# State-space stage: the second operand of the masked running sums moves from VectorE to GpSimd, and the decay products are taken in another order

## The chip, the cores and the metric

One core of a Trainium2 chip. The metric is the device time of one launch in microseconds, the median of three runs. The engines: PE (TensorE), DVE (VectorE), ACT (ScalarE), POOL (GpSimd), SP (SyncE), each with its own in-order instruction stream; streams wait for each other by semaphores.

## The reference

A two-layer block on 4096 tokens of width 128. The kernel runs one stage after another: mixture of experts, state-space layer, mixture of experts, FP4 feed-forward, attention, FP4 feed-forward. The change is in the state-space layer, which for 16 sequences of 256 tokens and 8 heads computes

```
logA = softplus(dt) * A                              # per token and head
lcs  = cumsum(logA)                                  # running sum over tokens
M    = where(tril, exp(lcs[l] - lcs[s]), 0)          # decay from token s to token l
G    = einsum(C, B);   y = einsum(G * M, x) + D * x
out  = residual + rms(y * silu(z)) @ W_out.T
```

The kernel handles a whole sequence of 256 tokens at once, so that the reference's scan over chunks of 64 becomes one masked product.

## The kernel before

A batch is one sequence: two token blocks (0 and 1) of 128. `ssm_layer` writes the stream of each engine by hand as a loop over batches. In the pass of batch b each engine mixes batch b (C·B products, masks, mixing), finishes batch b-1 (gating, output projection) and prepares b+1 (projections, convolution, decay), b+2 and b+3 (normalisation).

The decay M is made on PE. For the exponents lcs[l] - lcs[s] the log decay `a` of a token and head is split into a high and a low part, `ah` and `al` (L1385, L1386 in `log_decay`). Each is multiplied by the triangle `upto`, which gives 128 x 8 x 128 values per token block: `auh` is made by DVE (`a_upto`, L1391), `aul` by POOL (`a_upto_lo`, L1508), two instructions each per batch, of 1024 columns. PE then forms the exponents in `exponents` (L1133 to L1140): six groups per batch, half 0 and 1 (four heads each) times kind 0 (block 0 to 0), 1 (block 0 to 1) and 2 (block 1 to 1). Kind 0 needs only block 0 of `auh` and `aul`, kinds 1 and 2 only block 1 (kind 1 also adds `ah` and `al` of block 0). The groups alternate between two PSUM banks `d_ps`; ACT takes the exponential of each into `w` (`weights`, L1271) and so frees the bank.

The order of PE's stream in a pass (`batch` of the tensor engine), as far as it matters: the first C·B pair and mix_quad of b-1; projections x and bc0; the second C·B pair; project_out of b-1; projection bc1; **decay groups (0,0), (0,1), (0,2), (1,0)**; the third C·B pair (`cb_pair(b, u, 2)`, "cb2"); mix_quad(b, 0); projection bc2; **decay groups (1,1), (1,2)**; projection bc3; the fourth C·B pair; the transposes of x; projection z; dt. ACT's stream copies each B/C projection out and takes the exponentials in the same places.

`cb_pair` for pair p waits until the masks of pair p-1 are done (`q.gm_ready`), since both use the same two banks `g_ps`; mix_quad(b, 0) needs the masks of pairs 0 and 1. DVE's stream in a pass: mask pair 0, gate_y of b-1, `log_decay`, **`a_upto` for blocks 0 and 1**, bc_lo 0, convolve taps 3 and 2 (two tensor_scalar L1322, two scalar_tensor_tensor L1325), mask pair 1 (L1400), output variance, centring, taps 1 and 0, bc_lo 1, the scaled output, mask pair 2 and so on. The POOL stream: `a_upto_lo`, root_out (for the scaled output), squares and roots of b+3.

```
pe.wait_ge(q.auh_ready, 2 * b + 2)      # ahead of the first decay group: both blocks of
pe.wait_ge(q.aul_ready, 2 * b + 2)      # both products
```

Of the kernel before, what the change touches and what calls it, by code (L numbers as in the profile page):

```python
# [15 lines left out]
FP32 = mybir.dt.float32  # L16
# [3 lines left out]
ALU = mybir.AluOpType  # L20
# [4 lines left out]
P = 128  # L25
# [834 lines left out]
HEADS, STATE, TAPS = 8, 64, 4  # L860
# [7 lines left out]
PAIR_ROWS = [INNER, 0] + [2 * INNER + i * 2 * P for i in range(4)]  # L868
W_SPAN = 3 * P
MASKED = -32768.0  # L870


def ssm_place(nc, k):
# [138 lines left out]
def ssm_layer(nc, k):  # L1012
    m = k.ssm
    with ExitStack() as ctx:
# [7 lines left out]
        ah, al = sb("ah", [P, BLK, HEADS], FP32R), sb("al", [P, BLK, HEADS], FP32R)  # L1022
# [16 lines left out]
        q = Names()  # L1039
        sems = semaphores(nc, "ssm")  # L1040
# [3 lines left out]
        q.hth_ready, q.htl_ready, q.xpad_ready = sems("hth_ready htl_ready xpad_ready")  # L1044
        q.x_psum, q.z_psum, q.bc_psum = sems("x_psum z_psum bc_psum")
        q.dt_psum, q.v_ready, q.av_ready, q.ev_ready, q.ln_ready = sems("dt_psum v_ready av_ready ev_ready ln_ready")
        q.dt_own, q.a_ready, q.auh_ready, q.aul_ready, q.conv_own = sems("dt_own a_ready auh_ready aul_ready conv_own")
        q.cv_ready, q.xs_ready, q.zs_ready, q.bch_ready = sems("cv_ready xs_ready zs_ready bch_ready")
        q.bcl_ready, q.xst_psum, q.xtok_ready = sems("bcl_ready xst_psum xtok_ready")
        q.d_psum, q.w_ready, q.g_psum, q.gm_ready = sems("d_psum w_ready g_psum gm_ready")  # L1050
# [14 lines left out]
        with nc.Block() as block:  # L1065
            @block.tensor
            def _(pe):
# [51 lines left out]
                            last = nc.tensor.transpose(misc[:, at:at + P], xs[:, u, c, t * P:(t + 1) * P], k.ident[:, :])  # L1119
                    last.then_inc(q.xst_psum, 1)  # L1120

                def exponents(b, half, kinds):
                    if half == 0 and 0 in kinds:
                        pe.wait_ge(q.auh_ready, 2 * b + 2)
                        pe.wait_ge(q.aul_ready, 2 * b + 2)
                    over = [P, 4, P]
                    for kind in kinds:
                        j = 3 * half + kind
                        hh = slice(4 * half, 4 * half + 4)
                        blk, left = ((0, m.later), (1, m.ones_r), (1, m.later))[kind]  # L1130
                        out = d_ps[:, j % 2, :]
                        pe.wait_ge(q.w_ready, 6 * b + j + 1)
                        nc.tensor.matmul(out, left[:, :], auh[:, blk, hh, :], start=True, stop=False)  # L1133
                        nc.tensor.matmul(out, left[:, :], aul[:, blk, hh, :], start=False, stop=False)
                        if kind == 1:
                            nc.tensor.matmul(out, m.later[:, :], ah[:, 0, hh].unsqueeze(2).broadcast_to(over), start=False, stop=False)
                            last = nc.tensor.matmul(out, m.later[:, :], al[:, 0, hh].unsqueeze(2).broadcast_to(over),
                                                    start=False, stop=True)
                        else:
                            last = nc.tensor.matmul(out, m.ident_r[:, :], m.masked[:, :].unsqueeze(1).broadcast_to(over),  # L1140
                                                    start=False, stop=True)
                        last.then_inc(q.d_psum, 1)
# [42 lines left out]
                def batch(b, u, mixes=True, gates=True, ahead=3):  # L1185
                    if mixes:
                        cb_pair(b, u, 0)
                    if gates:
                        mix_quad(b - 1, 1 - u, 1)
                    if ahead >= 1:  # L1190
                        project_x(b + 1, 1 - u)
                        project_bc(b + 1, 1 - u, 0)
                    if mixes:
                        cb_pair(b, u, 1)
                    if gates:
                        pe.wait_ge(q.xtok_ready, b + 1)
                        project_out(b - 1)
                    if ahead >= 1:
                        project_bc(b + 1, 1 - u, 1)
                        exponents(b + 1, 0, (0, 1, 2))  # L1200
                        exponents(b + 1, 1, (0,))
                    if mixes:
                        cb_pair(b, u, 2)
                        mix_quad(b, u, 0)
                    if ahead >= 1:
                        project_bc(b + 1, 1 - u, 2)
                        exponents(b + 1, 1, (1, 2))
                        project_bc(b + 1, 1 - u, 3)
                    if mixes:
                        cb_pair(b, u, 3)  # L1210
                    if ahead >= 1:
                        transpose_xs(b + 1, 1 - u, gates)
                    if ahead >= 2:
                        transpose_h(b + 2)
                    if ahead >= 1:
                        project_z(b + 1, 1 - u)
                    if ahead >= 2:
                        project_dt(b + 2, u)
# [8 lines left out]
            def _(act):  # L1227
# [33 lines left out]
                    nc.scalar.activation(xtok[:, u, :, :], misc[:, :].rearrange("p (b c) -> p b c", c=INNER), ACT.Copy)\  # L1261
                        .then_inc(q.xtok_ready, 1)

                def weights(b, u, half, kinds):

                    act.wait_ge(q.y_psum, 8 * b)
                    for kind in kinds:
                        j = 3 * half + kind
                        act.wait_ge(q.d_psum, 6 * b + j + 1)
                        bank = d_ps[:, j % 2, :].rearrange("p (h l) -> p h l", l=P)  # L1270
                        nc.scalar.activation(w[:, u, 4 * half:4 * half + 4, kind * P:(kind + 1) * P], bank, ACT.Exp).then_inc(q.w_ready, 1)  # L1271
# [5 lines left out]
                def batch(b, u, mixes=True, gates=True, ahead=3):  # L1277
                    if ahead >= 1:
                        nc.scalar.preload_act_table(ACT.Exp)
                        x_pad(b + 1)  # L1280
                        bc_hi(b + 1, 1 - u, 0)
                    if gates:
                        square_y(b - 1)
                    if ahead >= 1:
                        bc_hi(b + 1, 1 - u, 1)
                        weights(b + 1, 1 - u, 0, (0, 1, 2))
                        weights(b + 1, 1 - u, 1, (0,))
                        bc_hi(b + 1, 1 - u, 2)
                        weights(b + 1, 1 - u, 1, (1, 2))
                        bc_hi(b + 1, 1 - u, 3)  # L1290
                        x_silu(b + 1, 1 - u)
                        x_tokens(b + 1, 1 - u)
                    if ahead >= 2:
                        ht_hi(b + 2, u)
                    if ahead >= 1:
                        z_silu(b + 1, 1 - u)
                    if ahead >= 2:
                        nc.scalar.preload_act_table(ACT.Exp)
                        softplus(b + 2)
# [7 lines left out]
            def _(dve):  # L1307
# [77 lines left out]
                    ch.link(nc.vector.tensor_copy(ah[:, :, :], a[:, :, :]))  # L1385
                    nc.vector.tensor_tensor(al[:, :, :], a[:, :, :], ah[:, :, :].bitcast(FP32), ALU.subtract).then_inc(q.a_ready, 1)  # L1386

                def a_upto(b, t):

                    dve.wait_ge(q.d_psum, 6 * b)  # L1390
                    nc.vector.tensor_tensor(auh[:, t, :, :], m.upto[:, :].unsqueeze(1).broadcast_to([P, HEADS, P]),  # L1391
                                            ah[:, t, :].bitcast(FP32).unsqueeze(2).broadcast_to([P, HEADS, P]), ALU.mult)\
                        .then_inc(q.auh_ready, 1)

                def masked_pair(b, u, p):
                    if p % 2 == 0:
                        dve.wait_ge(q.w_ready, 2 + 6 * b + (3 if p < 2 else 6))
                    dve.wait_ge(q.g_psum, 8 * b + 2 * p + 2)
                    for h in (2 * p, 2 * p + 1):
                        nc.vector.tensor_tensor(w[:, u, h, :], g_ps[:, h % 2, 0:W_SPAN], w[:, u, h, :], ALU.mult)\  # L1400
                            .then_inc(q.gm_ready, 1)
# [23 lines left out]
                def batch(b, u, mixes=True, gates=True, ahead=3):  # L1425
# [3 lines left out]
                        gate_y(b - 1, 1 - u)  # L1429
                    if ahead >= 1:  # L1430
                        log_decay(b + 1)
                        a_upto(b + 1, 0)
                        a_upto(b + 1, 1)
                        bc_lo(b + 1, 1 - u, 0)
                        convolve(b + 1, (3, 2))
                    if mixes:
# [45 lines left out]
            def _(pool):  # L1482
# [18 lines left out]
                    pool.wait_ge(q.var2_ready, b + 1)  # L1501
                    power(r2, var2).then_inc(q.r2_ready, 1)

                def a_upto_lo(b):
                    pool.wait_ge(q.a_ready, b + 1)
                    pool.wait_ge(q.d_psum, 6 * b)
                    for t in range(BLK):
                        nc.gpsimd.tensor_tensor(aul[:, t, :, :], m.upto[:, :].unsqueeze(1).broadcast_to([P, HEADS, P]),  # L1508
                                                al[:, t, :].bitcast(FP32).unsqueeze(2).broadcast_to([P, HEADS, P]), ALU.mult)\
                            .then_inc(q.aul_ready, 1)  # L1510

                def root_out(b):
                    pool.wait_ge(q.ovar_ready, b + 1)
# [1 line left out]

                def batch(b, u, mixes=True, gates=True, ahead=3):
                    if ahead >= 1:
                        a_upto_lo(b + 1)
                    if gates:
                        root_out(b - 1)  # L1520
                    if ahead >= 3:
                        squares(b + 3)
                        root(b + 3)
                        squares2(b + 3)
                        root2(b + 3)
# [776 lines left out]
```

## Time and profile before

| | |
|---|---|
| three runs | 1841.59, 1846.75, 1848.34 us, median 1846.75 |
| profiled execution | 1846.75 us, its span 1845.0 us |
| busy over the span | PE 1207.7, DVE 1273.7, ACT 789.9, POOL 941.3 us |
| state-space stage | its 32 POOL products of the running sums start between 376.4 and 783.6 us of the span |
| one batch in it | 27.8 and 26.7 us in the two shown below |
| `aul` products (POOL, L1508) | 32, mean 2809 ns, 89.3 us in all |
| `auh` products (DVE, L1391) | 32, mean 2068 ns, 64.8 us in all |

In the rows below a start is in microseconds from the start of the span; "idle before" in brackets is the time for which the engine stood still ahead of the row, and what ended it. POOL's durations include time in which the instruction couldn't move.

### The profile page before, as it was taken

Reading aid. Unit: us, or ns where it says so; the run is one execution under the profiler, and the core shown is the slowest. Engines: PE = TensorE matmul, PEld = TensorE weight load, DVE = VectorE, ACT = ScalarE, POOL = GpSimd, SP = SyncE. Lnnn points to the kernel's source line nnn. Section 1 sums busy time; section 2 is a strip of 40 time slices with the busy share of each in tenths; the row PEclk is TensorE's granted clock in tenths of the full one; section 3 lists DMA queues with packets and bytes.
Section 4 is the critical chain, followed back from the end, with each engine's and each line's share of the span. In section 5 each row is a group of like instructions: output and inputs, shape, how many; then the busy total and the mean of one; then the engine's idle time right before and its main releaser. Section 6 shows DMA issues by size and latency. Waiting matters only on the chain. (4 is left out here: it accounts for less than half of the span.)

```text
span 1845.0 us, 22776 instructions
## 1 busy us (share of the span) xinstructions
PE 1207.7 (65%) x7110; PEld 983.0 (53%) x7110; DVE 1273.7 (69%) x2463; ACT 789.9 (43%) x1572; POOL 941.3 (51%) x740
## 2 busy tenths in 40 slices
PE   3619992077887888867179950266646888874665
PEld 2517881066666666656168830144433888872444
DVE  4726772667777778646257636499847999957994
ACT  3408883445545545533068835133344111113331
POOL 4744674443334333226727754156533988944563
PEclk9999996568878877865589975588858999986887
DMA  5674762100000000001547722000000001110001
GB/s 154 232 261 167 243 236 84 35 1 1 0 0 0 0 0 0 1 1 43 190 132 248 250 73 91 12 0 1 0 7 1 12 12 22 23 23 0 0 1 46
DMA packets 74125, 120.10 MB, mean 65 GB/s; under 512 B 27728, under 2 KB 51136, under 8 KB 67136
## 3 DMA queue, kind: packets, MB, share of 16 engines
q1 hardware_dynamic: 61984, 98.43, 16.5%
q0 software_dynamic: 9984, 20.73, 3.2%
q8 instruction: 34, 0.56, 0.1%
q10 hardware_dynamic: 2080, 0.02, 0.1%
q14 instruction: 43, 0.35, 0.1%
HBM read 79.61 MB, written 39.54 MB: 65 GB/s over the span
## 5 line engine op out<-in xcount | busy, mean ns | idle before, releaser
L736 POOL DMA_INDIRECT moe_z<-ffn_orow,ffn_xb x184 | 206.5, 1122 | 154.3 <-DVE ffn_orow L717 111.0
L710 DVE TENSOR_TENSOR ffn_hl<-ffn_h,ffn_hh 128x512 fp32r<-128x512 f32 x184 | 129.3, 703 | 72.8 <-ACT ffn_h L677 68.1
L554 POOL DMA_INDIRECT moe_xg<-route_rows,route_idx x128 | 125.8, 983 | 53.6 <-issue 36.6
L2057 POOL TENSOR_TENSOR attn_v<-attn_e,attn_qkvw 128x1536 f32<-128x1536 f32 (+1 forms) x32 | 138.1, 4335 | 29.3 <-PE attn_sum L2080 16.0
L1508 POOL TENSOR_TENSOR ssm_l_aul<-ssm_upto,ssm_l_al 128x1024 fp32r<-128x1024 f32 x32 | 89.3, 2809 | 93.7 <-DVE ssm_l_al L1386 93.7
L2080 PE MATMUL attn_sum<-attn_v,const_ident 128*128 128x128 f32 x1024 | 125.4, 285 | 16.7 <-DVE attn_v L2057 13.9
L2080 PEld LDWEIGHTS attn_sum<-attn_v,const_ident 128*128 128x128 f32 x1024 | 122.4, 200 | 19.1 <-DVE attn_v L2057 15.6
L677 ACT ACTIVATE ffn_h<-ffn_up,moe_w 128x512 f32<-128x512 f32 x184 | 125.5, 685 | 0.0
L1669 PE MATMUL fp_g_ps<-fp_wg,fp_xqt 128*128 128x352 f32 x128 | 71.5, 651 | 68.7 <-DVE fp_h L1794 57.1
L676 ACT ACTIVATE ffn_hh<-ffn_up,moe_w 128x512 fp32r<-128x512 f32 x138 | 95.2, 690 | 41.4 <-PE ffn_up L631 27.9
L2114 ACT ACTIVATE attn_e<-attn_score 128x2048 f32<-128x2048 f32 x16 | 30.0, 1878 | 181.6 <-DVE attn_score L2154 181.6
L1271 ACT ACTIVATE ssm_l_w<-ssm_l_d 128x512 f32<-128x512 f32 x96 | 57.4, 598 | 83.9 <-PE ssm_l_d L1140 59.8
L1847 POOL TENSOR_TENSOR fp_ht<-fp_ht,fp_hr 128x352 f32<-128x352 f32 x64 | 62.5, 977 | 49.8 <-DVE fp_ht L1772 49.8
L629 PE MATMUL ffn_up<-ffn_xth,moe_w 128*128 128x512 f32 x184 | 81.8, 445 | 4.9 <-DVE ffn_xtl L702 4.9
L2203 POOL TENSOR_TENSOR attn_p<-attn_qkvw 128x2048 f32 (+1 forms) x16 | 64.2, 4014 | 34.6 <-POOLq L1917 34.6
L1733 ACT ACTIVATE fp_sg<-fp_g_ps 128x352 f32<-128x352 f32 x64 | 29.7, 464 | 120.3 <-PE fp_u_ps L1670 120.3
L1669 PEld LDWEIGHTS fp_g_ps<-fp_wg,fp_xqt 128*128 128x128 f32 x128 | 29.8, 256 | 93.8 <-DVE fp_h L1794 65.4
L702 DVE TENSOR_TENSOR ffn_xtl<-ffn_tin,ffn_xth 128x512 fp32r<-128x512 f32 x46 | 31.3, 681 | 68.7 <-ACT ffn_xth L664 68.7
L607 PE MATMUL ffn_tin<-const_ident,ffn_xb 128*128 128x128 f32 x184 | 29.5, 286 | 73.3 <-DMA ffn_xb<-moe_xg 73.3
L1400 DVE TENSOR_TENSOR ssm_l_w<-ssm_l_g,ssm_l_w 128x384 f32<-128x384 f32 x128 | 65.1, 550 | 17.6 <-PE ssm_l_g L1154 15.3
L1833 POOL TENSOR_TENSOR fp_rstd<-fp_var,fp_neghalf 128x4 f32<-128x4 f32 x16 | 24.2, 1516 | 102.4 <-DVE fp_var L1783 102.4
L806 DVE SCALAR_TENSOR_TENSOR join_total<-join_z,moe_gates,join_part 128x128 f32<-128x128 f32 x64 | 30.3, 533 | 66.4 <-ACT join_part L772 66.4
(335 smaller groups left out, 4134.6 us busy)
## 6 DMA issues: line engine op xcount, KB each, us to landing
moe_w<-moe_wpack SPq DMA_DIRECT2D x46, 1028.0 KB, 5.2
ffn_xb<-moe_xg SPq DMA_DIRECT2D x46, 264.0 KB, 4.7
moe_wpack<-moe_raw_pack SPq DMA_DIRECT2D x8, 1028.0 KB, 4.7
join_z<-moe_z SPq DMA_DIRECT2D x16, 512.0 KB, 4.0
moe_xg<-route_pad SPq DMA_DIRECT2D x23, 264.0 KB, 9.9
moe_raw_w<-in_L_ffn_w_dram SPq DMA_DIRECT2D x16, 256.0 KB, 5.6
moe_z<-ffn_orow,ffn_xb POOLq DMA_INDIRECT x184, 3.4
moe_xg<-route_rows,route_idx POOLq DMA_INDIRECT x128
```

The source lines that it names most:

```text
L554: nc.gpsimd.indirect_dma_start(m.xg[:, :], bass.IndirectOffsetOnAxis(ap=idx[:, j, i:i + 1], axis=0), rows[:, j, i, :], None).then_inc(m.sc ...
L629: nc.tensor.matmul(bank, hi, xth[:, u, :], start=True, stop=False)
L676: nc.scalar.activation(hh[:, i, :], bank, ACT.Gelu, bias=bias)
L677: nc.scalar.activation(h[:, i, :], bank, ACT.Gelu, bias=bias).then_inc(m.h_ready, 1)
L710: nc.vector.tensor_tensor(hl[:, i, :], h[:, i, :], hh[:, i, :].bitcast(FP32), ALU.subtract).then_inc(m.hl_ready, 1)
L736: nc.gpsimd.indirect_dma_start(m.z[:, :], bass.IndirectOffsetOnAxis(ap=xb[:, b % XBUFS, i, D:D + 1].bitcast(INT32), axis=0), orow[:, b % O ...
L1400: nc.vector.tensor_tensor(w[:, u, h, :], g_ps[:, h % 2, 0:W_SPAN], w[:, u, h, :], ALU.mult)\
L1508: nc.gpsimd.tensor_tensor(aul[:, t, :, :], m.upto[:, :].unsqueeze(1).broadcast_to([P, HEADS, P]), al[:, t, :].bitcast(FP32).unsqueeze(2).b ...
L1669: nc.tensor.matmul(g_ps[:, t % 2, 0:I], left, m.wg[:, :], start=True, stop=True)
L2057: return ops.tensor_tensor(cube(out[:, :])[:, keys], cube(e[:, part, :])[:, keys], value, ALU.mult)
L2080: last = nc.tensor.matmul(sum_ps[:, part, kind * ROW:(kind + 1) * ROW], k.ident[:, :], src[:, g * ROW:(g + 1) * ROW], start=g == 0, stop=g ...
L2203: nc.gpsimd.tensor_tensor(cube(p1[:, part, :]), as_query(feature(m, part, 0, 1)), as_key(feature(m, part, 1, 1)), ALU.mult).then_inc(s.p1_ ...
```

## The change

`a_upto` leaves DVE. POOL makes all four products of a batch, block by block: `ah` of block 0, `al` of block 0, `ah` of block 1, `al` of block 1, each counted on one semaphore `au_ready`. PE waits for two of them ahead of the first kind-0 group and for all four ahead of the first kind-1 group. The six decay groups are taken in the order (0,0), (1,0), then (0,1), (0,2), (1,1), (1,2): two of them where four stood, four where two stood. ACT takes the exponentials in the same order. The mask pairs 0 and 1 wait for four exponentials in place of three.

```
+DECAY_ORDER = ((0, 0), (1, 0), (0, 1), (0, 2), (1, 1), (1, 2))
...
-                def exponents(b, half, kinds):
-                    if half == 0 and 0 in kinds:
-                        pe.wait_ge(q.auh_ready, 2 * b + 2)
-                        pe.wait_ge(q.aul_ready, 2 * b + 2)
+                def exponents(b, parts):
                     over = [P, 4, P]
-                    for kind in kinds:
-                        j = 3 * half + kind
+                    for half, kind in parts:
+                        j = DECAY_ORDER.index((half, kind))
+                        if half == 0 and kind < 2:
+                            pe.wait_ge(q.au_ready, 4 * b + 2 + 2 * kind)
...
                         project_bc(b + 1, 1 - u, 1)
-                        exponents(b + 1, 0, (0, 1, 2))
-                        exponents(b + 1, 1, (0,))
+                        exponents(b + 1, DECAY_ORDER[:2])
...
                         project_bc(b + 1, 1 - u, 2)
-                        exponents(b + 1, 1, (1, 2))
+                        exponents(b + 1, DECAY_ORDER[2:])
                         project_bc(b + 1, 1 - u, 3)
...
-                def a_upto(b, t):
-
-                    dve.wait_ge(q.d_psum, 6 * b)
-                    nc.vector.tensor_tensor(auh[:, t, :, :], m.upto[:, :].unsqueeze(1).broadcast_to([P, HEADS, P]),
-                                            ah[:, t, :].bitcast(FP32).unsqueeze(2).broadcast_to([P, HEADS, P]), ALU.mult)\
-                        .then_inc(q.auh_ready, 1)
-
                 def masked_pair(b, u, p):
                     if p % 2 == 0:
-                        dve.wait_ge(q.w_ready, 2 + 6 * b + (3 if p < 2 else 6))
+                        dve.wait_ge(q.w_ready, 2 + 6 * b + (4 if p < 2 else 6))
...
                         log_decay(b + 1)
-                        a_upto(b + 1, 0)
-                        a_upto(b + 1, 1)
                         bc_lo(b + 1, 1 - u, 0)
...
-                def a_upto_lo(b):
+                def a_upto(b):
+
                     pool.wait_ge(q.a_ready, b + 1)
                     pool.wait_ge(q.d_psum, 6 * b)
                     for t in range(BLK):
-                        nc.gpsimd.tensor_tensor(aul[:, t, :, :], m.upto[:, :].unsqueeze(1).broadcast_to([P, HEADS, P]),
-                                                al[:, t, :].bitcast(FP32).unsqueeze(2).broadcast_to([P, HEADS, P]), ALU.mult)\
-                            .then_inc(q.aul_ready, 1)
+                        for part, whole in ((ah, auh), (al, aul)):
+                            nc.gpsimd.tensor_tensor(whole[:, t, :, :], m.upto[:, :].unsqueeze(1).broadcast_to([P, HEADS, P]),
+                                                    part[:, t, :].bitcast(FP32).unsqueeze(2).broadcast_to([P, HEADS, P]), ALU.mult)\
+                                .then_inc(q.au_ready, 1)
```

## Rows read from the trace of the kernel before

**Rows 1.** Windows, two batches: us; busy PE, PEld, DVE, ACT, POOL; PEclk; DMA.

```profile
507.50:535.30 27.80, 23.15 (x158) 18.98 (x160) 21.08 (x46) 14.98 (x24) 9.75 (x8) 0.75 0.00 0
535.30:562.00 26.70, 21.36 (x174) 17.42 (x170) 21.07 (x46) 14.41 (x23) 9.75 (x8) 0.87 0.00 0
```

**Rows 2.** Timeline, one batch, DVE and POOL: start us, us, engine line op, count.

```profile
507.35 0.17 DVE L1386 TENSOR_TENSOR ssm_l_al<-ssm_l_a,ssm_l_ah 128x16 fp32r<-128x16 f32 x1
507.44 1.22 DVE L1391 TENSOR_TENSOR ssm_l_auh<-ssm_upto,ssm_l_ah 128x1024 fp32r<-128x1024 f32 x1
507.68 2.73 POOL L1508 TENSOR_TENSOR ssm_l_aul<-ssm_upto,ssm_l_al 128x1024 fp32r<-128x1024 f32 x1 [4.11 <-DVE ssm_l_al L1386]
508.57 2.92 DVE L1391 TENSOR_TENSOR ssm_l_auh<-ssm_upto,ssm_l_ah 128x1024 fp32r<-128x1024 f32 x1
510.37 2.87 POOL L1508 TENSOR_TENSOR ssm_l_aul<-ssm_upto,ssm_l_al 128x1024 fp32r<-128x1024 f32 x1
511.41 0.68 DVE L1335 TENSOR_TENSOR ssm_l_bcl<-ssm_l_pj,ssm_l_bch 128x512 fp32r<-128x512 f32 x1
512.01 1.70 DVE L1322 TENSOR_SCALAR ssm_l_cv<-ssm_l_xpad,ssm_cw,ssm_cb 128x256 f32<-128x256 f32 x2
514.76 1.02 DVE L1400 TENSOR_TENSOR ssm_l_w<-ssm_l_g,ssm_l_w 128x384 f32<-128x384 f32 x2
```

**Rows 3.** One line's instructions, L1322: min/median/max ns.

```profile
L1322 DVE TENSOR_SCALAR ssm_l_cv<-ssm_l_xpad,ssm_cw,ssm_cb x32: 400/891/1383, 380.8 to 786.6; 128x256 f32<-128x256 f32 x32
```

**Rows 4.** One line's instructions, L1496 and L2203: POOL products, min/median/max ns.

```profile
L1496 POOL TENSOR_TENSOR ssm_l_sq<-ssm_l_xn x16: 613/615/618, 364.0 to 746.0; 128x256 f32<-128x256 f32 x16
L2203 POOL TENSOR_TENSOR attn_p<-attn_qkvw x16: 3863/3890/5918, 1409.8 to 1614.8; 128x2048 f32 x12, 128x2048 f32<-128x2048 f32 x4
```

**Rows 5.** Timeline, DVE and POOL, the second half of the convolution.

```profile
516.75 0.48 DVE L1325 SCALAR_TENSOR_TENSOR ssm_l_cv<-ssm_l_xpad,ssm_cw,ssm_l_cv 128x256 f32<-128x256 f32 x1
516.91 0.79 POOL L1488 TENSOR_TENSOR ssm_l_sq<-ssm_l_xc 128x256 f32<-128x256 f32 x1 [0.29 <-DVE ssm_l_xc L1342]
517.15 0.84 DVE L1325 SCALAR_TENSOR_TENSOR ssm_l_cv<-ssm_l_xpad,ssm_cw,ssm_l_cv 128x256 f32<-128x256 f32 x1
```

**Rows 6.** Timeline, PE, the batch of rows 2, from bc1 to bc3.

```profile
512.10 0.41 PE L1079 MATMUL ssm_l_pj<-ssm_l_hth,ssm_wl 128*128 128x256 f32 x1
513.48 0.79 PE L1133 MATMUL ssm_l_d<-ssm_l_auh,ssm_later 128*128 128x512 f32 x1 [0.96 <-POOL ssm_l_aul L1508]
518.40 0.39 PE L1154 MATMUL ssm_l_g<-ssm_l_bch 64*128 64x256 f32 x2
520.02 0.39 PE L1077 MATMUL ssm_l_pj<-ssm_l_hth,ssm_wh 128*128 128x256 f32 x1
520.83 0.40 PE L1133 MATMUL ssm_l_d<-ssm_l_auh,ssm_ones_r 128*128 128x512 f32 x1
522.42 0.28 PE L1077 MATMUL ssm_l_pj<-ssm_l_hth,ssm_wh 128*128 128x256 f32 x1
```

**Rows 7.** Timeline, another batch: DVE's first product, PE's start, cb2.

```profile
589.70 4.05 DVE L1391 TENSOR_TENSOR ssm_l_auh<-ssm_upto,ssm_l_ah 128x1024 fp32r<-128x1024 f32 x2
595.75 0.79 PE L1133 MATMUL ssm_l_d<-ssm_l_auh,ssm_later 128*128 128x512 f32 x1 [2.30 <-POOL ssm_l_aul L1508]
600.50 0.39 PE L1154 MATMUL ssm_l_g<-ssm_l_bch 64*128 64x256 f32 x2
```

**Rows 8.** Window after the idle; then PE's cb and projection at low clock.

```profile
596.00:597.00 1.00, 1.00 (x3) 0.81 (x4) 0.88 (x2) 0.00 (x0) 0.00 (x0) 0.50 0.00 0
612.20 0.58 PE L1154 MATMUL ssm_l_g<-ssm_l_bch 64*128 64x256 f32 x2
615.10 0.58 PE L1077 MATMUL ssm_l_pj<-ssm_l_hth,ssm_wh 128*128 128x256 f32 x1
```

**Rows 9.** Timeline, ACT and DVE: the SiLU of x, the next log_decay.

```profile
525.23 0.63 ACT L1257 ACTIVATE ssm_l_xs<-ssm_l_cv 128x512 f32<-128x512 f32 x1
534.54 0.17 DVE L1382 SCALAR_TENSOR_TENSOR ssm_l_sp<-ssm_l_v,ssm_l_ln 128x16 f32<-128x16 f32 x1
```

More of the change, by code:

```diff
@@ L1046, in ssm_layer @@
         q.dt_psum, q.v_ready, q.av_ready, q.ev_ready, q.ln_ready = sems("dt_psum v_ready av_ready ev_ready ln_ready")
-        q.dt_own, q.a_ready, q.auh_ready, q.aul_ready, q.conv_own = sems("dt_own a_ready auh_ready aul_ready conv_own")
+        q.dt_own, q.a_ready, q.au_ready, q.conv_own = sems("dt_own a_ready au_ready conv_own")
         q.cv_ready, q.xs_ready, q.zs_ready, q.bch_ready = sems("cv_ready xs_ready zs_ready bch_ready")
@@ L1262, in x_tokens, with weights @@
                         .then_inc(q.xtok_ready, 1)
-                def weights(b, u, half, kinds):
+                def weights(b, u, parts):
                     act.wait_ge(q.y_psum, 8 * b)
-                    for kind in kinds:
-                        j = 3 * half + kind
+                    for half, kind in parts:
+                        j = DECAY_ORDER.index((half, kind))
                         act.wait_ge(q.d_psum, 6 * b + j + 1)
@@ L1285, in batch @@
                         bc_hi(b + 1, 1 - u, 1)
-                        weights(b + 1, 1 - u, 0, (0, 1, 2))
-                        weights(b + 1, 1 - u, 1, (0,))
+                        weights(b + 1, 1 - u, DECAY_ORDER[:2])
                         bc_hi(b + 1, 1 - u, 2)
-                        weights(b + 1, 1 - u, 1, (1, 2))
+                        weights(b + 1, 1 - u, DECAY_ORDER[2:])
                         bc_hi(b + 1, 1 - u, 3)
@@ L1517, in batch @@
                     if ahead >= 1:
-                        a_upto_lo(b + 1)
+                        a_upto(b + 1)
                     if gates:
```

## The prediction

> **What bounds the kernel now.** I read four views. The stage windows first: in the state-space stage no engine is full. A batch takes 26.7 to 27.8 us, VectorE (DVE) works 21 us of it, TensorE (PE) 21 to 23 us, ScalarE (ACT) some 15 us, GpSimd (POOL) under 10 us [rows 1]. So no sum of busy times sets the time; a chain through several engines does. The timelines show it. I count from T0, the end of `al` (L1386): 507.35 + 0.17 = 507.52 us in one batch [rows 2], and 589.78 in another, where the `auh` product starts at 589.70, again 0.08 ahead of the end of `al` [rows 7].
>
> From T0 the chain goes: POOL's two `aul` products, the last one ending at 510.37 + 2.87 = 513.24, T0+5.7 [rows 2]; PE, which starts the decay products at 513.48, T0+5.96 [rows 6], after 2.30 us of idle named "<- POOL aul" in the other batch, at 595.75, also T0+5.97 [rows 7]; four decay groups; the third C·B pair, "cb2", at 518.40, T0+10.9 [rows 6] or T0+10.7 [rows 7]; mix_quad; the third B/C projection, "bc2", at 520.02; two more decay groups from 520.83; the last B/C projection, "bc3", at 522.42, T0+14.9 [rows 6]. After bc3 nothing that the change touches is left: its copy, the SiLU table and the SiLU of x at 525.23, the transposes, z, dt, softplus, gating, and the next `log_decay` at 534.54 [rows 9], each of which waits for the one before. So what moves bc3 against T0 moves each batch by as much, and since the next stage starts when this one is over, it moves the end of the kernel too. The change bears on all 16 batches; in 15 of them (b = 0 to 14) there are masks and C·B pairs between the two groups of decay products.
>
> **DVE and POOL hold each other up.** This decides the case. `auh` number one runs 1.22 us by itself. Number two is issued at 508.57 and takes 2.92: it begins to move when POOL's first product ends (510.41) and needs 1.08 more. POOL's second product starts at 510.37 and takes 2.87: it moves when `auh` number two is done at 511.49, and needs 1.75 more [rows 2]. The next DVE instruction that reads and writes SBUF alone, the first tensor_scalar of `convolve`, is issued at 512.01 and ends 0.15 us after POOL's last product [rows 2]; over all 32 such instructions the times go from 400 ns to 1383 ns, half of them held [rows 3]. `bc_lo`, which takes one of its inputs from PSUM, isn't held: it ends after 0.68 while POOL's second product runs on [rows 2]; the mask products are of the same kind. So two things are to be read off: POOL's product by itself is not 2.8 us, and DVE and POOL take turns. For POOL alone: a product of 256 columns takes 613 ns, one of 2048 columns 3863 [rows 4]; the line between them gives 613 + 768/1792 x 3250 = 2.0 us at 1024 columns, an estimate. 2.87 with 1.0 us of it held agrees.
>
> **The change, part by part.**
> (1) *DVE loses both `auh` products*, 511.49 - 507.44 = 4.05 us a batch, 1.84 of it waiting [rows 2]. By itself this is worth nothing: DVE's mask pair 1 ends at 514.76 + 1.02 = T0+8.3 [rows 2], 2.6 us ahead of cb2, which waits behind PE's decay groups.
> (2) *POOL makes four products in place of two*, `ah` and `al` of half 0, then of half 1: 8.0 us by itself. The two of half 0 are all that the first two decay groups now need: POOL starts at T0+0.16 [rows 2], ends them at about T0+4.1, against T0+5.7 now. POOL's other work (root_out, squares) is queued behind; `root_out` waits for `ovar`, which DVE computes after mask pair 1, so it loses nothing more than DVE does.
> (3) *DVE meets POOL earlier and four times.* After `log_decay` come `bc_lo` 0, two tensor_scalar (TS1, TS2), two scalar_tensor_tensor (STT1, STT2) of `convolve`, then mask pair 1. These four read and write SBUF only, and POOL now has four products in a row. Whether they take turns between such short instructions is shown elsewhere in the same batch: POOL's square is waiting while one STT runs, slips in ahead of the next, and that next one takes 0.84 in place of 0.48 [rows 5]. So: product 1 ends at T0+2.16; TS1 was issued before that (only `bc_lo` stands ahead of it, from whose start to TS1's it is 0.6 [rows 2]) and ends at +2.31; product 2 runs 1.75 to 2.0 from there, +4.1; TS2 +4.25; product 3 +6.05; STT1 0.3 later [rows 5], +6.35; product 4 +8.15; STT2 +8.45; mask pair 1 takes 1.02 [rows 2], +9.5; PE sees it at +9.6. Now it is at +8.3. DVE, rid of 4 us of work, comes 1.2 us later.
> (4) *PE and ACT do groups (0,0) and (1,0) early, the other four after bc2.* The early two start at T0+4.3 where PE is free, or at T0+5.0, when bc1 ends (512.10 + 0.41) [rows 6], and take 1.6 to 2.6 us (four took 518.40 - 513.48 = 4.9 with the clock mostly low): over at +6 to +7.6. Then PE idles 2.0 to 3.6 us until cb2, which needs mask pair 1. What is late next is therefore DVE, not POOL and not PE. cb2 comes at +9.6 against +10.8: 1.2 gained. cb2 to bc2 takes 1.62, bc2 0.81, as now [rows 6]. Then four groups stand where two stood; two took 522.42 - 520.83 = 1.59 [rows 6], with two PSUM banks between PE and ACT, so four take 3.2 to 3.6: 1.8 more. bc3 comes at 9.6 + 1.62 + 0.81 + 3.4 = T0+15.4, against T0+14.9: **0.5 us later a batch**, at the full clock.
> (5) *The clock.* After the 2.30 us idle at T0+3.7 PE ran at 0.50 of full speed, 1.2 GHz [rows 7, 8]; that fell on decay groups then. After the change a longer idle falls ahead of cb2 and mix_quad, which at the low level take 615.10 - 612.20 = 2.90 in place of 1.62 [rows 6, 8]: 1.3 us more, so 1.8 in place of 0.5. It isn't sure how far it reaches: bounds are nothing, and bc2 and the decay groups too (another 1.9 by the same ratio). In batches like the one from 507.5 the clock is low already in this stretch (0.75 over the batch), in those like the one from 535.3 it isn't (0.87) [rows 1]; they are about half and half. I take 0.5 for 8 batches and 1.8 for 7, as the rows with a long idle are nearest to the second kind: 4 + 12.6 = 16.6 us.
> (6) The rest is nothing: one semaphore in place of two, the mask pair's wait for 4 exponentials in place of 3 (all were there a batch before), and batch -1, which has no masks and where POOL's longer row is covered by projections.
>
> The profiled execution has 1846.75 us beside its span of 1845.0, and the median of the three runs is the same 1846.75. So 1846.75 + 16.6 = **1863.4 us**.
>
> What the Trainium skill has on POOL's price: "GPSIMD Engine Reference", section 3.1, gives 4497 ns for a two-input tensor_tensor of 2048 f32 columns; the row here has 3863, so the measurement decides. By the page a 1024-column product would be 2.25 us, an estimate, cb2 would be a microsecond later, and the sum 1878.
> What it says on the shared port: "SBUF — State Buffer", section "Who interferes with whom", has the later of the two fully blocked while the other holds the pair. The rows on `auh` agree, and it speaks against moving work here; were there no such hold, the time would be that of the first rival's far end.
>
> **The rivals.**
> *DVE gets through between POOL's products (faster).* The place is TS1/TS2: TS2 may be ready before POOL's next product asks. Each DVE instruction that isn't held takes 1.8 us off mask pair 1. With one, cb2 comes at +7.8 and bc3 at +13.6, 1.3 earlier: 15 x 1.3 = 20, so 1827; if the clock is low all the same, 1846. With none held the early decay groups set cb2 (+7.6 or +6.2): 1.5 x 8 + 2.9 x 7 = 32, so 1815. It turns faster where cb2 starts before T0+9.1 (full clock) or T0+7.8 (low). For: TS streams briefly. Against: [rows 2, 5], where a POOL product that waits always goes next.
> *The low clock reaches through the four decay groups:* 1.9 more a batch where it does, 1877 to 1902.
> *POOL's 2.8 is its own cost:* then product 4 ends at +11.4, bc3 comes 3.7 to 5 later, 1902 to 1922. Against it: [rows 4].
> *The chain has slack that I don't see after bc3* (or gains on DVE later in the batch make up): 1840 to 1855. Against: [rows 9] follow each other with waits.
>
> **How the numbers follow.** Chances: the forecast 0.53 (1855 with the clock high in all batches, 1874 with it low in all), low clock through the groups 0.10, POOL slower 0.04, DVE through 0.23 (two thirds of it below 1837), slack 0.10. The measurement can tell about 0.5%, 9 us. Faster: 0.17. Within: 0.08 of the DVE case, 0.09 of the slack case, 0.09 of the forecast's low end, 0.26. Slower: 0.57. The range 1830 to 1890 leaves out half of the DVE case (0.1), and 0.08 above.
>
> **What would show it.** POOL's four products near 2.0 us each, evenly spaced, the last ending at T0+8; in `convolve` TS1, TS2, STT1, STT2 each ending just after a product; mask pair 1 at T0+8.5; PE idle 2 to 3.6 us ahead of cb2, ended by the masks; bc3 at T0+15 to +17. If TS2 has 0.4 us and mask pair 1 starts before T0+7, my step (3) is wrong and the kernel is faster; if products take 2.7, step (2) is.

## The result, and the profile after

The changed kernel takes 1898.19 us (median of four runs, 1895.94 to 1900.31) against 1846.24 for the one before: 1.0285 times as long, 95% interval 1.0262 to 1.0308. That is 52 us more. The prediction was 1863.4 in a range of 1830 to 1890, so the sign came out and the size did not. The profiled execution has 1898.28 us, its span 1896.6.

The first part of the page, busy time over the span, share and count:

```profile
PE 1241.1 (65%) x7110; PEld 1010.4 (53%) x7110; DVE 1272.8 (67%) x2431; ACT 790.2 (42%) x1572; POOL 971.4 (51%) x772
```

DVE gave away 64.8 us of products and is busy for as long as before (1273.7). What it does instead is in the timeline of DVE and POOL in one batch, the counterpart of [rows 2]. The columns are start in the span, duration, engine, line and operation; T0 is again the end of `al`, 521.84 + 0.18 = 522.02:

```profile
521.84 0.18 DVE L1384 TENSOR_TENSOR ssm_l_al<-ssm_l_a,ssm_l_ah 128x16 fp32r<-128x16 f32 x1
522.18 1.90 POOL L1499 TENSOR_TENSOR ssm_l_auh<-ssm_upto,ssm_l_ah 128x1024 fp32r<-128x1024 f32 x1 [6.28 <-DVE ssm_l_al L1384]
522.89 1.34 DVE L1320 TENSOR_SCALAR ssm_l_cv<-ssm_l_xpad,ssm_cw,ssm_cb 128x256 f32<-128x256 f32 x1
524.03 1.95 POOL L1499 TENSOR_TENSOR ssm_l_aul<-ssm_upto,ssm_l_al 128x1024 fp32r<-128x1024 f32 x1
524.15 1.98 DVE L1320 TENSOR_SCALAR ssm_l_cv<-ssm_l_xpad,ssm_cw,ssm_cb 128x256 f32<-128x256 f32 x1
525.94 1.94 POOL L1499 TENSOR_TENSOR ssm_l_auh<-ssm_upto,ssm_l_ah 128x1024 fp32r<-128x1024 f32 x1
526.17 2.00 DVE L1323 SCALAR_TENSOR_TENSOR ssm_l_cv<-ssm_l_xpad,ssm_cw,ssm_l_cv 128x256 f32<-128x256 f32 x1
527.85 2.07 POOL L1499 TENSOR_TENSOR ssm_l_aul<-ssm_upto,ssm_l_al 128x1024 fp32r<-128x1024 f32 x1
528.09 2.11 DVE L1323 SCALAR_TENSOR_TENSOR ssm_l_cv<-ssm_l_xpad,ssm_cw,ssm_l_cv 128x256 f32<-128x256 f32 x1
530.32 1.02 DVE L1391 TENSOR_TENSOR ssm_l_w<-ssm_l_g,ssm_l_w 128x384 f32<-128x384 f32 x2
```

Read it as pairs. Each POOL product takes 1.90 to 2.07 us; each of the four DVE instructions of `convolve` is issued while a product runs and ends 0.15 to 0.3 us after that product (524.23 after 524.08, 526.13 after 525.98, 528.17 after 527.88, 530.20 after 529.92). The same four ends are in 13 of the 14 whole batches. In 11 of these the first tensor_scalar is issued only 0.2 to 0.3 us ahead of the end of product 1 and takes 0.41 to 0.47, so that three are held for long and not four; the masks come at the same place all the same. An STT that took 0.48 when free [rows 5] occupies DVE for 2.0 to 2.1. The 4.05 us of product that left DVE came back as waiting, and mask pair 1, queued behind, starts at T0+8.3 and ends at T0+9.3 where it ended at T0+8.3 before.

The same over all instructions of these lines (min/median/max ns), against [rows 3] for L1320 (L1322 before):

```profile
L1320 DVE TENSOR_SCALAR ssm_l_cv<-ssm_l_xpad,ssm_cw,ssm_cb x32: 405/1876/1985, 378.1 to 832.3; 128x256 f32<-128x256 f32 x32
...
L1499 POOL TENSOR_TENSOR ssm_l_auh<-ssm_upto,ssm_l_ah x32: 1897/1920/1950, 375.9 to 834.1; 128x1024 fp32r<-128x1024 f32 x32
L1499 POOL TENSOR_TENSOR ssm_l_aul<-ssm_upto,ssm_l_al x32: 1897/1966/2076, 377.8 to 836.0; 128x1024 fp32r<-128x1024 f32 x32
```

PE in the same batch, with ACT's SiLU and the next `log_decay`, the counterpart of [rows 6, 9]:

```profile
526.11 0.50 PE L1133 MATMUL ssm_l_d<-ssm_l_auh,ssm_later 128*128 128x512 f32 x1 [0.52 <-POOL ssm_l_aul L1499]
527.37 0.40 PE L1140 MATMUL ssm_l_d<-ssm_masked,ssm_ident_r 128*128 128x512 f32 x1
531.40 0.58 PE L1154 MATMUL ssm_l_g<-ssm_l_bch 64*128 64x256 f32 x2 [3.63 <-DVE ssm_l_w L1391]
534.31 0.58 PE L1078 MATMUL ssm_l_pj<-ssm_l_hth,ssm_wh 128*128 128x256 f32 x1
535.75 0.63 PE L1133 MATMUL ssm_l_d<-ssm_l_auh,ssm_ones_r 128*128 128x512 f32 x1
540.01 0.28 PE L1078 MATMUL ssm_l_pj<-ssm_l_hth,ssm_wh 128*128 128x256 f32 x1
542.82 0.63 ACT L1256 ACTIVATE ssm_l_xs<-ssm_l_cv 128x512 f32<-128x512 f32 x1
543.50 0.66 PE L1120 MATMUL ssm_l_misc<-const_ident,ssm_l_xs 128*128 128x128 f32 x4 [1.79 <-ACT ssm_l_xs L1256]
552.31 0.17 DVE L1380 SCALAR_TENSOR_TENSOR ssm_l_sp<-ssm_l_v,ssm_l_ln 128x16 f32<-128x16 f32 x1
```

The two early groups are over at T0+5.75. Then PE stands still for 3.63 us until DVE's masks let cb2 go, at T0+9.4. From there the same work takes longer than before: cb2 to bc2 2.91 us where [rows 6] had 1.62, bc2 1.44 where it had 0.81, and bc3 is at T0+18.0. Why is in the windows (length, busy time of PE, PEld, DVE, ACT, POOL, then the granted clock):

```profile
530.00:531.00 1.00, 0.00 (x0) 0.00 (x0) 0.88 (x3) 0.00 (x0) 0.00 (x0) 0.81 0.00 0
532.00:533.00 1.00, 1.00 (x14) 0.88 (x16) 1.00 (x3) 0.00 (x0) 0.70 (x2) 0.50 0.00 0
536.00:537.00 1.00, 1.00 (x3) 0.75 (x3) 0.97 (x5) 0.59 (x1) 0.00 (x0) 0.50 0.00 0
538.00:539.00 1.00, 1.00 (x5) 0.60 (x4) 0.00 (x0) 0.86 (x2) 0.00 (x0) 1.00 0.00 0
...
544.00:550.00 6.00, 5.22 (x36) 4.44 (x38) 2.27 (x8) 4.45 (x7) 1.57 (x3) 0.52 0.00 0
575.00:581.00 6.00, 5.22 (x35) 4.51 (x37) 2.19 (x8) 4.38 (x7) 1.48 (x3) 0.50 0.00 0
```

Towards the end of the idle the clock falls from 1.00 to 0.50, the lower of its two levels (1.2 GHz). It stays there for cb2, mix_quad, bc2 and the first of the four late groups, and is up again at 538. After bc3 PE waits another 1.79 us for the SiLU, and the clock falls a second time, for the rest of the batch. In the kernel before that second fall came in only one of two batches; these are its windows behind bc3 of the batches from 507.5 and from 535.3:

```profile
527.00:533.00 6.00, 5.22 (x40) 3.97 (x38) 2.62 (x8) 4.81 (x8) 0.99 (x2) 0.50 0.00 0
555.00:561.00 6.00, 5.22 (x58) 4.54 (x56) 3.76 (x11) 5.33 (x8) 1.85 (x3) 1.00 0.00 0
```

So a batch is lost in two places. I read T0, bc3 and the next T0 of the 14 whole batches (b = 1 to 14 being prepared) off the timelines of each kernel; the means, in us:

| | T0 to bc3 | bc3 to the next T0 | batch |
|---|---|---|---|
| before | 15.27 (14.6 to 16.0) | 11.85 (10.8 in 7 batches, 12.8 to 13.0 in 7) | 27.12 |
| after | 17.48 (16.8 to 18.0) | 13.26 (12.9 to 13.6 in all) | 30.74 |
| difference | 2.21 | 1.41 | 3.62 |

14 x 3.62 = 50.7 of the 52 us.

### The profile page after: what moved, and what is told of

Its sections match the earlier page's. It is cut to its first block and busy times, and to the rows that moved or that the text cites. A ratio compares the mean times of both kernels' runs of the same rounds, so it can differ in the third digit from the quotient of the medians.

```text
span 1896.6 us, 22764 instructions
## 1 busy us (share of the span) xinstructions
PE 1241.1 (65%) x7110; PEld 1010.4 (53%) x7110; DVE 1272.8 (67%) x2431; ACT 790.2 (42%) x1572; POOL 971.4 (51%) x772
## 5 line engine op out<-in xcount | busy, mean ns | idle before, releaser
L736 POOL DMA_INDIRECT moe_z<-ffn_orow,ffn_xb x184 | 202.7, 1102 | 158.0 <-DVE ffn_orow L717 114.7
L1499 POOL TENSOR_TENSOR ssm_l_auh<-ssm_upto,ssm_l_ah 128x1024 fp32r<-128x1024 f32 x32 | 61.5, 1921 | 114.7 <-DVE ssm_l_al L1384 114.7
L1234 ACT ACTIVATE ssm_l_bch<-ssm_l_pj 128x512 fp32r<-128x512 f32 x64 | 38.3, 598 | 160.7 <-PE ssm_l_pj L1080 159.0
L1323 DVE SCALAR_TENSOR_TENSOR ssm_l_cv<-ssm_l_xpad,ssm_cw,ssm_l_cv 128x256 f32<-128x256 f32 x96 | 94.3, 1023 | 1.1
L1333 DVE TENSOR_TENSOR ssm_l_bcl<-ssm_l_pj,ssm_l_bch 128x512 fp32r<-128x512 f32 x64 | 44.1, 689 | 72.0 <-ACT ssm_l_bch L1234 71.9
L1154 PE MATMUL ssm_l_g<-ssm_l_bch 64*128 64x256 f32 (+1 forms) x256 | 49.2, 381 | 53.1 <-DVE ssm_l_w L1391 53.1
L1078 PE MATMUL ssm_l_pj<-ssm_l_hth,ssm_wh 128*128 128x256 f32 x192 | 78.3, 408 | 1.9 <-ACT ssm_l_xpad L1248 1.4
```

The source lines that it names most:

```text
L736: nc.gpsimd.indirect_dma_start(m.z[:, :], bass.IndirectOffsetOnAxis(ap=xb[:, b % XBUFS, i, D:D + 1].bitcast(INT32), axis=0), orow[:, b % O ...
L1078: nc.tensor.matmul(out, wh, xh, start=True, stop=False)
L1323: last = nc.vector.scalar_tensor_tensor(cv[:, c, :], tap, m.cw[:, c, t:t + 1], cv[:, c, :], ALU.mult, ALU.add)
```

## The experiments

Two theories at the start. **Held masks, and the clock behind them**: the four short DVE instructions that take turns with POOL's products delay mask pair 1, PE idles, and the low clock that follows makes the loss. **Order**: two groups early and four late is by itself the worse split, whoever makes the products.

**Ten matmuls that nobody needs, in PE's idle** (after, with ten products into a decay bank that is overwritten afterwards; nothing on DVE or POOL changes):

```
                         exponents(b + 1, DECAY_ORDER[:2])
+                    if mixes and ahead >= 1:
+                        pe.wait_ge(q.w_ready, 6 * (b + 1) + 3)
+                        for _ in range(10):
+                            nc.tensor.matmul(d_ps[:, 0, :], m.ident_r[:, :], m.masked[:, :].unsqueeze(1).broadcast_to([P, 4, P]),
+                                             start=True, stop=True)
                     if mixes:
                         cb_pair(b, u, 2)
```

> The changed kernel, with ten 512-column products that nothing uses put on PE in the idle ahead of cb2 (into the free bank, overwritten by the next group): some 2.2 us at the full clock. If the low clock after the idle makes the difference between the 0.5 us a batch of the forecast's full-clock sum and the measured 3.5: cb2 still at T0+9.4, then 1.6 + 0.8 + 3.4 to bc3 at T0+15.2 against +18.0, 42 us less, 1856. If the clock isn't it (hold and order alone): 1895 to 1905.

Measured: 1848.16 us, 1.0012 (1.0002 to 1.0022) of before. PE's timeline in one batch (T0 = 508.29), and a window in the stretch that was idle:

```profile
514.15 2.60 PE L1204 MATMUL ssm_l_d<-ssm_masked,ssm_ident_r 128*128 128x512 f32 x10
517.67 0.39 PE L1154 MATMUL ssm_l_g<-ssm_l_bch 64*128 64x256 f32 x2 [0.92 <-DVE ssm_l_w L1396]
519.28 0.39 PE L1078 MATMUL ssm_l_pj<-ssm_l_hth,ssm_wh 128*128 128x256 f32 x1
520.09 0.40 PE L1133 MATMUL ssm_l_d<-ssm_l_auh,ssm_ones_r 128*128 128x512 f32 x1
523.52 0.28 PE L1078 MATMUL ssm_l_pj<-ssm_l_hth,ssm_wh 128*128 128x256 f32 x1
```

```profile
516.00:517.00 1.00, 0.75 (x4) 0.26 (x2) 0.88 (x2) 0.00 (x0) 0.19 (x1) 1.00 0.00 0
```

cb2 starts at 517.67, T0+9.4, to a tenth where it was, still released by DVE's masks. But cb2 to bc2 is 1.61 us again, bc2 0.81, and bc3 is at T0+15.2. Over the 14 batches T0 to bc3 is 15.34 and bc3 to the next T0 11.89 (10.8 in 8 of them). In one of the 14 the useless products themselves end later than the masks and hold cb2 until T0+10.6. 50 us come back from useless work alone, against 42 expected: 2.14 a batch ahead of bc3 and 1.36 behind it; the expectation had counted only the first. So the loss against the kernel before is the clock, in both places. The late masks are not free by that: this version still waits for them, and the one that brings them forward instead (below) is 43 us faster still.

**The order alone** (before, with the six groups in the new order and the waits moved to the block that a group needs; DVE still makes `auh`):

```
-                        exponents(b + 1, 0, (0, 1, 2))
-                        exponents(b + 1, 1, (0,))
+                        exponents(b + 1, DECAY_ORDER[:2])
...
-                        exponents(b + 1, 1, (1, 2))
+                        exponents(b + 1, DECAY_ORDER[2:])
```

> The kernel before, with the new order of decay groups and exponentials alone (two ahead of cb2, four behind bc2, block 0 waited for alone); VectorE still makes `auh`. Held masks: mask pair 1 ends at T0+8.3 as before, PE idles 1 to 2 us ahead of cb2, bc3 at T0+14.2 with the clock up and +16.5 with it low: 1836 to 1870, well under the changed kernel. Order rival: all or most of the loss is here, 1885 to 1898.

ACT takes the exponentials in the same order. Measured: 1848.96, 1.0013 (1.0000 to 1.0026). The order costs nothing that can be told. It does turn the wait at cb2 from PE's own groups to DVE's masks, as this line of PE shows (T0 = 513.79, cb2 at T0+8.3):

```profile
522.11 0.39 PE L1155 MATMUL ssm_l_g<-ssm_l_bch 64*128 64x256 f32 x2 [2.46 <-DVE ssm_l_w L1399]
```

This version has an idle ahead of cb2 as well, 2.55 us in the mean of the 14 batches against 3.55 in the changed kernel, and pays for it too: where the clock stays up from cb2 on (5 batches) bc3 comes at T0+14.2, where it falls (9) at +15.7 to +17.0.

**The products alone** (after, with four groups early and two late, the split of before):

```
-                        exponents(b + 1, DECAY_ORDER[:2])
+                        exponents(b + 1, DECAY_ORDER[:4])
...
-                        exponents(b + 1, DECAY_ORDER[2:])
+                        exponents(b + 1, DECAY_ORDER[4:])
```

> The changed kernel, but groups (0,0), (1,0), (0,1), (0,2) stand ahead of cb2 and (1,1), (1,2) behind bc2: four and two as before the change. Held masks: PE uses the time till T0+9.4, in which it idled 3.6 us, for (0,1) and (0,2) as soon as POOL's fourth product is there (T0+7.9); cb2 at T0+10 to +11, bc3 at T0+14 to +16: 1835 to 1865. Order rival: the whole loss comes back, 1842 to 1851, since the split is that of before. POOL's row: PE waits for it as it did, 1846 plus 15 times 2.2 us (T0+7.9 against +5.7), 1879.

ACT's exponentials are split in the same way. Measured: 1842.26, 0.9953 (0.9926 to 0.9981). This time fits both theories, so by itself it decides nothing. The timeline (T0 = 508.99) tells what sets cb2 now: DVE's masks are as late as in the changed kernel, at T0+8.3, and cb2 comes later still, at T0+11.1, behind PE's groups that wait for POOL's fourth product:

```profile
517.30 1.02 DVE L1391 TENSOR_TENSOR ssm_l_w<-ssm_l_g,ssm_l_w 128x384 f32<-128x384 f32 x2
...
517.03 0.57 PE L1133 MATMUL ssm_l_d<-ssm_l_auh,ssm_ones_r 128*128 128x512 f32 x1 [2.17 <-POOL ssm_l_aul L1499]
...
520.09 0.58 PE L1154 MATMUL ssm_l_g<-ssm_l_bch 64*128 64x256 f32 x2
```

Against the 1846.98 us of the kernel before beside them, order alone is +2.0 us and products alone -4.7; both together are +52. Neither half of the change is slow against the kernel before. Only their meeting is, where the idle ahead of cb2 is longest.

**The masks ahead of the held instructions** (after, with the first two taps of `convolve` behind mask pair 1 in DVE's stream):

```
                         bc_lo(b + 1, 1 - u, 0)
-                        convolve(b + 1, (3, 2))
                     if mixes:
                         masked_pair(b, u, 1)
+                    if ahead >= 1:
+                        convolve(b + 1, (3, 2))
```

> The changed kernel, with VectorE's convolution taps 3 and 2 moved behind mask pair 1; POOL's four products and the new order of the groups stay. Counted from T0, the end of `al`. Theory (held masks): only mask pair 1's place behind four held instructions makes cb2 late. It then comes at T0+2, cb2 follows the early two groups at T0+6 to +7.6 without idle, the clock stays up, bc3 at T0+12 to +13.5 against +18.0 in the changed kernel and +14.9 before: 1805 to 1830 us, faster than the kernel before. Rival (order): the four groups behind bc2 cost the time wherever the masks are: 1870 to 1898. Rival (POOL's row): the products that come at T0+8 are what is late: 1890 to 1900.

Measured: 1804.87, 0.9772 (0.9733 to 0.9811), at the lower edge of what was expected. DVE and PE in one batch (T0 = 499.40):

```profile
500.53 1.01 DVE L1391 TENSOR_TENSOR ssm_l_w<-ssm_l_g,ssm_l_w 128x384 f32<-128x384 f32 x2
501.46 3.92 DVE L1320 TENSOR_SCALAR ssm_l_cv<-ssm_l_xpad,ssm_cw,ssm_cb 128x256 f32<-128x256 f32 x2
...
505.02 0.39 PE L1154 MATMUL ssm_l_g<-ssm_l_bch 64*128 64x256 f32 x2
511.78 0.39 PE L1078 MATMUL ssm_l_pj<-ssm_l_hth,ssm_wh 128*128 128x256 f32 x1 [0.74 <-DVE ssm_l_bcl L1333]
```

The masks are done at T0+2.1, cb2 follows PE's two groups with no idle at T0+5.6, and bc3 is at T0+12.4. DVE is still held (3.92 us for two tensor_scalar), but nobody who sets the end waits for it, but for 0.74 us ahead of bc3. One edit of order on DVE turns 52 us lost into 42 gained.

**How many held instructions stand ahead of the masks.** Two more variants of the changed kernel. In the first, only one tap moves behind the masks, so two instructions meet POOL and not four:

```
-                        convolve(b + 1, (3, 2))
+                        convolve(b + 1, (3,))
                     if mixes:
                         masked_pair(b, u, 1)
+                    if ahead >= 1:
+                        convolve(b + 1, (2,))
```

> The changed kernel with only tap 2 (two of the four held instructions) behind mask pair 1. Held masks: two holds of 1.9 us are left ahead of it, so it starts at T0+4.5, ends at +5.5, and cb2 comes at the end of the early groups as in e1: 1800 to 1815. Rival (POOL and VectorE share the time rather than take turns): mask pair 1 near T0+6 or later, cb2 late by 1 to 2 us, 1820 to 1860.

Measured: 1799.01, 0.9745 (0.9722 to 0.9769); DVE, T0 = 498.79:

```profile
500.23 2.67 DVE L1320 TENSOR_SCALAR ssm_l_cv<-ssm_l_xpad,ssm_cw,ssm_cb 128x256 f32<-128x256 f32 x2
503.02 1.02 DVE L1391 TENSOR_TENSOR ssm_l_w<-ssm_l_g,ssm_l_w 128x384 f32<-128x384 f32 x2
```

In the second the order stays and each product has 512 columns; PE takes the decays of heads 0 to 3 for heads 4 to 7 as well, so half of the products is left out and the result is not that of the reference:

```
-                        hh = slice(4 * half, 4 * half + 4)
+                        hh = slice(0, 4)
...
-                        nc.gpsimd.tensor_tensor(whole[:, t, :, :], m.upto[:, :].unsqueeze(1).broadcast_to([P, HEADS, P]),
-                                                part[:, t, :].bitcast(FP32).unsqueeze(2).broadcast_to([P, HEADS, P]), ALU.mult)\
+                        nc.gpsimd.tensor_tensor(whole[:, t, 0:4, :], m.upto[:, :].unsqueeze(1).broadcast_to([P, 4, P]),
+                                                part[:, t, 0:4].bitcast(FP32).unsqueeze(2).broadcast_to([P, 4, P]), ALU.mult)\
```

> The changed kernel with POOL's four products cut to the first four heads, 512 columns in place of 1024; heads 4 to 7 take the decays of heads 0 to 3, so part of the computation is left out. VectorE's stream is untouched. Held masks: the holds go with the length of the products, about 1.1 us each; mask pair 1 starts at T0+4.6 in place of +8.3, cb2 no later than T0+6.2, the clock stays up: 1798 to 1815. Rival (VectorE's four instructions are late for another reason, a semaphore or their chain): mask pair 1 at T0+7.5 or later and 1880 to 1898.

Measured: 1795.02, 0.9724 (0.9700 to 0.9747); POOL and DVE, T0 = 493.87:

```profile
494.04 1.04 POOL L1499 TENSOR_TENSOR ssm_l_auh<-ssm_upto,ssm_l_ah 128x512 fp32r<-128x512 f32 x1 [4.89 <-DVE ssm_l_al L1384]
...
498.97 1.02 DVE L1391 TENSOR_TENSOR ssm_l_w<-ssm_l_g,ssm_l_w 128x384 f32<-128x384 f32 x2
```

Masks start at T0+4.2 and T0+5.1, where the theory wanted 4.5 and 4.6: their place follows, to half a microsecond, the number of held instructions times the length of a product. Both times lie a little below the expected ranges. Behind bc3 these two take 11.83 and 11.72 us in the mean, against 13.26 in the changed kernel, so the loss there is gone as well.

**Is the product on POOL needed for that gain?** The kernel before with the masks ahead of the taps, and then with the new order of the groups as well; DVE makes `auh` in both. The edits are those of the late taps and of the order, shown above.

> The kernel before, with taps 3 and 2 behind mask pair 1 and nothing else. Held masks: before the change cb2 stands behind PE's four decay groups at T0+10.9, not behind the masks (ended at T0+8.3), so masks that end near T0+5.6 gain nothing: 1840 to 1851. Rival (the late convolution is good by itself, whatever the rest): 1800 to 1825, as in e1.

> The kernel before with the new order of groups and the late convolution; VectorE still makes `auh`. Held masks: mask pair 1 starts after the two `auh` products and `bc_lo`, T0+4.6 to +5.2, and ends near T0+6; block 0 is ready at T0+2.9, the early groups end at T0+5.5 to +7, cb2 at T0+6.2 to +7, bc3 at T0+12 to +13, as in e1: 1800 to 1820, so that moving the product to POOL gives nothing of e1's gain. Rival (e1's gain comes from POOL making all products): 1840 to 1850.

Measured: late taps alone 1846.32, 0.9997 (0.9983 to 1.0011); with the order **1791.55, 0.9714 (0.9679 to 0.9749)**. Alone, the masks come at T0+4.5 instead of +7.2 and cb2 stays behind PE's four groups (T0+10.7 in the mean, +11.2 before). With the order too (T0 = 493.55), DVE, PE, and the window of the whole batch:

```profile
498.05 1.00 DVE L1399 TENSOR_TENSOR ssm_l_w<-ssm_l_g,ssm_l_w 128x384 f32<-128x384 f32 x2
...
499.11 0.39 PE L1155 MATMUL ssm_l_g<-ssm_l_bch 64*128 64x256 f32 x2 [0.36 <-DVE ssm_l_w L1399]
...
504.99 0.28 PE L1078 MATMUL ssm_l_pj<-ssm_l_hth,ssm_wh 128*128 128x256 f32 x1
```

```profile
493.00:515.80 22.80, 18.71 (x174) 15.42 (x172) 20.49 (x48) 15.25 (x24) 9.74 (x8) 1.00 0.00 0
```

cb2 at T0+5.6, bc3 at T0+11.4, and a clock that doesn't fall once in this batch (nor in five others of the 14). This version beats both kernels, and its time lies 8 us below the expected range. It lies 7 us below the best one that computes everything with four products on POOL (1799.01); their intervals overlap, so what the runs show is that moving the product adds no gain that can be measured. Order alone is worth nothing (+2.0 us) and late taps alone are worth nothing (-0.3); together they give 55 us. cb2 has two releasers, PE's own groups and DVE's masks. The late taps alone leave it behind the groups; the order alone lets it come at T0+8.3, but behind an idle, and with four groups still to do (bc3 at 15.34 in the mean, against 15.27). Together they bring it to T0+5.6 with 0.36 us of idle.

## Why the prediction was right or wrong

**(1) An earlier mask pair 1 is worth nothing by itself in the old order: shown.** The late taps alone bring mask pair 1 of the kernel before 2.7 us earlier and gain 0.3 us of 1846.6: with the old order nobody waits for DVE there.

**(2) Four products of 2.0 us each: right.** 1.90 to 2.07, the last one ending at T0+7.9 (forecast 8.15). "GPSIMD Engine Reference", section 3.1, of the Trainium skill, from which a product would have been 2.25 us by an estimate, is above these rows; cb2 came at 9.4 and not a microsecond later, so the row of 3863 ns was the better base.

**(3) Four DVE instructions take turns with them: right.** Mask pair 1 over at T0+9.3 (forecast 9.5), cb2 at +9.4 (forecast 9.6). The rival by which DVE gets through had 0.23; in 13 of the 14 whole batches each of the four ends behind its product, and in the first the last one runs free (0.47) and the masks still start at T0+8.35. "SBUF — State Buffer" of the Trainium skill, section "Who interferes with whom", has the later one fully blocked, and the timeline agrees four times in the batch shown, for tensor_scalar and for scalar_tensor_tensor on two SBUF inputs.

**(4) The split of the groups, +0.5 a batch "at the full clock": bc3 right, what it was set against wrong.** bc3 was forecast at T0+15.4, and with the clock held up by useless work it is at 15.34. But the 14.9 that I set against it belongs to one kind of batch; the other kind has bc3 at +15.8 to 16.0, and the mean is 15.27. So against the kernel before as it ran the changed kernel with its idle filled costs about 0.1 a batch: 1848.16 against 1846.98. Nor is 14.9 a time at the full clock: from T0 to bc3 of that batch the granted clock is 0.77. What the old order takes with the clock up is in three of the 14 batches of the kernel with the late taps alone, where the clock is 0.94 to 1.00 up to bc3 and nobody waits for the masks. This is one of them, from T0 to bc3:

```profile
641.15:654.57 13.42, 10.19 (x77) 8.08 (x77) 13.21 (x26) 5.05 (x9) 7.34 (x5) 1.00 0.00 0
```

bc3 is at T0+13.4 in all three. With the clock up on both sides the change would thus cost some 1.8 us a batch, an estimate from 15.25 (the mean of the 13 filled batches in which the masks release cb2) and 13.4, and not 0.5; the kernel before loses as much to a low clock of its own (15.27 in the mean against 13.4).

**(5) The clock: this is the step that failed.** I wrote that after the idle cb2 and mix_quad take "1.3 us more" and took it for 7 of the 15 batches, with "bc2 and the decay groups too" as a bound. It came in every batch, and larger: 2.14 us in the mean between T0 and bc3 (17.48 against 15.34 with the idle filled), 1.5 in 4 batches, where the clock falls only towards the end of mix_quad or behind it (bc3 at 16.8), and 2.3 to 2.7 in the other 10, like the one shown. The bounds were 0 and 1.3 + 1.9 = 3.2; the value taken, 0.6 in the mean, lay too low between them. Two readings were wrong in it. First, I took half of the batches as paying nothing new because their clock was "low already in this stretch". It was not; these are the windows from cb2 to bc3 in the batches from 507.5 and 535.3 of the kernel before:

```profile
518.40:522.42 4.02, 4.02 (x42) 3.31 (x42) 3.73 (x10) 1.69 (x3) 0.69 (x1) 1.00 0.00 0
547.13:551.28 4.15, 4.15 (x43) 3.44 (x43) 2.90 (x8) 1.70 (x3) 0.69 (x1) 0.97 0.00 0
```

The 0.75 against 0.87 of [rows 1] comes from behind bc3, as the windows of 6 us above show. The low stretch ahead of cb2 is in both kinds (0.77 and 0.79 from T0 to bc3) and lay on the decay groups that now stand elsewhere; the new idle brings its own fall. Second, I stopped the low stretch at the end of mix_quad. The trace of before had the answer: behind the 2.30 us idle the clock is 0.50 [rows 8], and in the batches from 507.5 and 535.3 the windows of 1 us show it low for 6 to 7 us at a time. The rival with the low clock through the four decay groups, "1877 to 1902", is the nearest to what came, at a chance of 0.10: the clock stayed low through cb2, mix_quad, bc2 and the first of the four groups. Its range holds 1898 only with the help of what follows, and mine ended at 1890.

**A sentence ahead of the steps failed too**: "After bc3 nothing that the change touches is left", so that a batch would lose what bc3 loses. Behind bc3 a batch lost another 1.41 us: half of the batches of the kernel before ran this part at the full clock and took 10.8 for it, and in the changed kernel none does. With the idle filled 8 of 14 do, and the loss is gone (11.89 against 11.85). So of the 3.6 us a batch, measured against the kernel before as it ran, some 0.1 is left with the idle filled, 2.1 is the clock ahead of bc3 and 1.4 the clock behind it; I had 0.5, 0.6 and nothing.

What stays open: why the clock, once down, stays down for several us while PE works (6.8 us in the batch shown, from 530.6 to 537.5), and why the same wait for the SiLU (1.80 us before, 1.79 after) brings it down in some batches and not in others. Not tried: mask pair 1 even ahead of `auh` in the best version, where its 4.05 us are what the masks still wait for.

## What to carry to other kernels

On an in-order engine ask what stands ahead of the one instruction that others wait for, and not how busy the engine is: here two edits of order, neither worth anything alone, gained 55 us, and moving 65 us of work to another engine added nothing that could be measured. Where DVE and POOL both work from SBUF, work handed to POOL can come back as waiting on DVE: here about one product's length for each DVE instruction that met one. Price an idle of PE with the low clock on all the work behind it and in every batch, and look beyond the next wait.

## What the runs showed of the hardware that I had not expected

The turns are strict in the batch shown: a tensor_scalar that takes 0.41 us at its shortest takes 1.34 and 1.98 us there and ends 0.15 us behind POOL's product, and POOL hardly pays for it: its products start 1.85 to 1.91 us apart and take 1.90 to 2.07. Useless work can pay: ten 512-column matmuls a batch, 2.60 us of PE, give back 50 us of 52. And the fall of the clock has a price inside one kernel too: in the best version the six batches in which it doesn't fall take 22.2 us, the six in which it is low for 6.8 to 9.5 us in all take 24.4 to 24.9.
